# Attention: the gated share of each row on POOL, from reciprocals that DVE writes to SBUF first in its step

## What was changed

DVE takes the reciprocals of the row sums as the first operation of its step, no longer between the maxima and the subtraction, and writes them to a tile in SBUF instead of a spare strip of a PSUM bank. The product with the gate moves from DVE to POOL, where it is the first operation of the step. DVE's outputs wait for it as before, by the same semaphore.

```diff
+    inv = [m.sb(f"inv{b}", [P, 4, 2]) for b in two]
...
+            def weigh(i, s):
+                i, s = duo(i, s)
+                sb, t, b = s // DUOS_S, s % DUOS_S // DUOS_T, s // 2 % 2
+                if s % DUOS_S == 1:
+                    pool.wait_ge(gate_in[sb], 32 * (i + 1))
+                pool.wait_ge(inverted[b], use(i, s, 4) + 1)
+                pool.nop(nofuse=True)
+                pool.tensor_tensor(share[b][:, :, :], inv[b][:, :, :],
+                                   gate[sb][:, t, :].unsqueeze(1).to_broadcast([P, 4, 2]),
+                                   ALU.mult).then_inc(shared[b], 1)
+
             def step(i, s):
+                if exists(i, s):
+                    weigh(i, s + 1)
                 if exists(i, s + 4):
                     for n in (4, 5):
                         if by(s + n) == BY_POOL:
...
-                dve.reciprocal(inverse(b), sums[:, :, :, HD]).then_inc(inverted[b], 1)
-
-            def weigh(i, s):
-                sb, t, b, n, _ = bank_of(i, s)
-                if s % DUOS_S == 1:
-                    dve.wait_ge(gate_in[sb], 32 * (i + 1))
-                dve.wait_ge(inverted[b], n + 1)
-
-                dve.tensor_tensor(share[b][:, :, :], inverse(b),
-                                  gate[sb][:, t, :].unsqueeze(1).to_broadcast([P, 4, 2]),
-                                  ALU.mult).then_inc(shared[b], 1)
+                dve.reciprocal(inv[b][:, :, :], sums[:, :, :, HD]).then_inc(inverted[b], 1)
...
             def step(i, s):
+                if exists(i, s):
+                    invert(i, s + 1)
                 if exists(i, s + 8):
                     maxima(i, s + 9)
                     maxima_global(i, s + 9)
-                if exists(i, s):
-                    invert(i, s + 1)
                 if exists(i, s + 8):
                     lower_global(i, s + 9)
-                if exists(i, s):
-                    weigh(i, s + 1)
                 if exists(i, s + 4) and by(s + 4) == BY_DVE:
                     low(i, s + 4)
```

More of the change, by code:

```diff
@@ L2035, in bank_of @@
                     "p (u g n) -> p u g n", u=4, g=2)
-            def inverse(b):
-                return psO[b][:, 8 * VW:8 * VW + 8].rearrange("p (u g) -> p u g", u=4)
             def invert(i, s):
```

## The program it belongs to

```python
local_mask = jnp.abs(idx[None, :] - idx[:, None]) <= W_LOCAL          # 64
scores = jnp.where(local_mask[None, None], einsum('bhqd,bhkd->bhqk', q, k) * scale, -jnp.inf)
attn_local = einsum('bhqk,bhkd->bhqd', softmax(scores), v)
attn_global = einsum('bhqg,bhgd->bhqd', softmax(einsum('bhqd,bhgd->bhqg', q, k_g) * scale), v_g)
gate = sigmoid(hidden_states @ Wg + bg)
out = (1.0 - gate) * attn_local + gate * attn_global                   # 16 heads of 16
```

## The kernel as it stood

| | before |
|---|---|
| time, median of 3 (lowest to highest) | 2879.56 us (2878.16 to 2884.45) |
| profiled execution: time / span | 2882.03 us / 2880.3 us |
| busy over the span | PE 2541.6, DVE 1702.2, POOL 1697.8, ACT 1597.8 us |
| busy in 1300 to 1700 us, all of it attention | DVE 387.86, ACT 359.25, PE 349.75, POOL 333.36 us |
| granted TensorE clock in that stretch | 1.00 |
| DVE's maxima (L2003) in that stretch | 136, so one step in 2.94 us |

### Profiler output for the unedited kernel

The page is one execution under the profiler, slowest core; times in us unless marked ns, Lnnn a source line. Parts: engine busy times, 40 slices in busy tenths (PEclk is TensorE's granted clock), DMA queues, the critical chain, the costliest instruction groups (busy, mean ns, idle before and its releaser), DMA issues. The chain is left out here.

```text
span 2880.3 us, 86837 instructions
## 1 busy us (share of the span) xinstructions
PE 2541.6 (88%) x26699; PEld 2160.5 (75%) x26700; DVE 1702.2 (59%) x4722; ACT 1597.8 (55%) x3504; POOL 1697.8 (59%) x1910
## 2 busy tenths in 40 slices
PE   6659999999998994888888888878849999999998
PEld 5438888888887553777777777746637888888887
DVE  7853333333333784999999999958833333333332
ACT  6734333444443563889898898846713433344443
POOL 6754445445454453888888888846735445445554
PEclk9659999999999997999999999989969999999999
DMA  9624444444444796444444444326514444444444
GB/s 260 221 58 74 77 77 73 75 77 76 75 77 72 186 227 135 95 94 93 99 96 98 96 95 101 85 94 205 171 35 76 76 77 76 73 75 77 75 77 70
DMA packets 583168, 291.65 MB, mean 101 GB/s; under 512 B 404360, under 2 KB 560650, under 8 KB 582796
## 3 DMA queue, kind: packets, MB, share of 16 engines
q1 hardware_dynamic: 510656, 208.20, 30.7%
q0 software_dynamic: 60992, 73.45, 16.7%
q10 hardware_dynamic: 11404, 8.66, 1.0%
HBM read 162.84 MB, written 98.97 MB: 91 GB/s over the span
## 5 line engine op out<-in xcount | busy, mean ns | idle before, releaser
L1210 DVE SCALAR_TENSOR_TENSOR ffn_hT<-ffn_psH,ffn_hT 128x512 f16<-128x512 f32 x544 | 375.8, 691 | 886.1 <-ACT ffn_hT L1172 886.1
L1118 PE MATMUL ffn_psH<-ffn_xT,const_w 128*128 128x256 f16 x6528 | 740.1, 274 | 10.4 <-DMA ffn_xT<-ffn_parts 10.4
L1132 PE MATMUL ffn_psY<-const_w,ffn_hT 128*128 x6528 | 737.9, 273 | 8.1 <-DVE ffn_hT L1210 8.0
L1118 PEld LDWEIGHTS ffn_psH<-ffn_xT,const_w 128*128 x6528 | 641.1, 98 | 87.9 <-issue 11.4
L1132 PEld LDWEIGHTS ffn_psY<-const_w,ffn_hT 128*128 128x128 f16 x6528 | 639.5, 98 | 84.3 <-issue 9.5
L1181 ACT ACTIVATE ffn_y<-ffn_psY,ffn_entry 128x256 f32<-128x256 f32 x272 | 114.2, 471 | 651.7 <-PE ffn_psY L1132 638.1
L1172 ACT ACTIVATE ffn_hT<-ffn_psH 128x512 f16<-128x512 f32 x544 | 324.4, 597 | 219.5 <-PE ffn_psH L1118 215.3
L1954 ACT ACTIVATE att_prob<-att_psS,att_shift 128x192 f32<-128x192 f32 x1024 | 347.9, 423 | 82.3 <-DVE att_probG L2018 80.6
L1740 POOL TENSOR_TENSOR att_probT<-att_prob,att_probT 128x512 f16<-128x512 f32 x320 | 371.1, 1160 | 25.6
L422 POOL DMA_INDIRECT scratch_list<-route_entry,route_slot_i x256 | 246.0, 961 | 107.2 <-issue 88.3
L1890 PE MATMUL att_psT<-const_ident,att_prob 128*128 128x128 f32 x1536 | 264.1, 286 | 47.2 <-DVE att_probT L2025 41.5
(11 more groups left out here) (203 smaller groups left out, 4114.1 us busy)
## 6 DMA issues: line engine op xcount, KB each, us to landing
att_k<-scratch_ks SPq DMA_DIRECT2D x192, 96.0 KB
route_w<-in_L_ffn_W SPq DMA_DIRECT2D x16, 1024.0 KB, 7.1
att_v<-scratch_vs SPq DMA_DIRECT2D x32, 408.0 KB, 3.3
scratch_vs<-qkv_vrow SPq DMA_DIRECT2D x16, 544.0 KB, 8.1
att_v<-scratch_vs SPq DMA_DIRECT2D x32, 272.0 KB, 3.8
att_v<-scratch_vs SPq DMA_DIRECT2D x64, 136.0 KB, 3.6
route_x<-in_L_attn_hidden_states SPq DMA_DIRECT2D x16, 512.0 KB, 8.8
scratch_acc<-in_L_attn_hidden_states SPq DMA_DIRECT2D x16, 512.0 KB
```

Source lines behind the costliest of these rows:

```text
L1118: ins = pe.matmul(psH[f2][:, f * SLOTS:(f + 1) * SLOTS], w1[:, wh, k * FFN + col:k * FFN + col + P], xT[b][:, xh, k, :], start=(k == 0 and ...
L1132: ins = pe.matmul(psY[b][:, h * D:(h + 1) * D], hT[b][hh][:, f, h * P:(h + 1) * P], w2[:, wh, f * D:(f + 1) * D], start=(f == 0 and (wh, h ...
L1210: dve.scalar_tensor_tensor(hT[b][1][:, 2 * f2:2 * f2 + 2, :].rearrange("p f n -> p (f n)"), psH[f2][:, :], 0.0, hT[b][0][:, 2 * f2:2 * f2 ...
```

## Measured

Run time went up by 0.56%.

The kernel after takes 2896.92 us (median of 6, 2891.59 to 2901.10) against 2879.88 us before (median of 6, 2878.16 to 2884.45): ratio 1.0056, 95% interval 1.0041 to 1.0071, so 17.0 us slower. The profiled execution is one of the faster ones, 2892.61 us.

What follows compares the result with a forecast made beforehand. DVE was taken to set the attention loop's pace. Per four steps, about 0.35 us of wait less 0.25 saved plus a little lost slack made 0.13 us, over 64 rounds 8 us: 2888 us, range 2862 to 2906.

Steps and rivals of the forecast that it cites:

- The wait at the new hand-over: Attention loop, step after POOL's double split: DVE's output product would wait for POOL's share; the other three steps find POOL in time.
- The size of that wait: Share follows POOL's sum, ending 1511.68 us against DVE's product start at 1511.67; 0.3 to 0.4 us late, about 0.35 per round.
- a faster DVE pulls POOL along in part: POOL's double split begins when ACT delivers, and ACT follows DVE's earlier step, so POOL would come earlier only in part.
- POOL as the second engine: Attention loop: DVE sets the pace, busy 387.86 of 400 us; POOL is second, with one long stretch every four steps.
- DVE's saving: Attention loop: 0.05 us less per step with a DVE split, 0.1 us in the one without, 0.25 us per four steps.
- The time: Whole kernel: 0.13 us more per four steps over 64 rounds, 8 us, giving 2888 us; slower had a chance of 0.50.
- a little lost slack: Last term of the sum per four steps, added to about 0.35 - 0.25 to make 0.13 us.

## Looking back

### Why the prediction was right, and which of its terms were not

The main cause of the measured loss: DVE's output product waits in each round of four steps for a share that POOL makes too late in its own order. DVE saves 0.25 us a round by the change (11.80 to 11.55 us, measured with the product left out and nothing to wait for), and the wait puts 0.46 us back: 12.01 us. Over the 64 rounds the difference of 0.21 us is 13 us; the attention grew from 751.2 to 763.5 us.

- *The wait at the new hand-over: right.* The prediction said that DVE's output product would wait for POOL's share in one step of four, the one after POOL splits two tiles in a row, as the share there stands behind both splits and the sum. The wait is found in 33 of 33 rounds of a stretch of 400 us, and nowhere else in a round. With the share moved ahead of the sum in POOL's order, and no other change, the round fell from 12.01 to 11.75 us and the time from 2896.92 to 2874.56 us, a little under the kernel before.
- *The size of that wait, 0.3 to 0.4 us, 0.35 us in the sum: too small; 0.46 us were measured.* It was taken as the length of the share alone, at no more than 0.32 us, behind a sum that ended just when DVE began its product. The share took only 0.20 us and its signal 0.04 us. What was left out is that DVE, having saved its 0.25 us, comes to the product that much earlier while POOL doesn't: its splits begin when ACT has delivered, and run without a gap from there to the share (1499.45 to 1503.52 us). POOL's sum ended at 1503.37 us, when DVE could have begun at 1503.10. So 0.27 + 0.20 us, less small overlaps, make 0.46 us. The prediction said that a faster DVE pulls POOL along in part; in this step it did not.
- *POOL as the second engine: a misreading.* In 1300 to 1700 us of the kernel before ACT was busy for 359.25 us and TensorE for 349.75 us, POOL for 333.36 us. What made DVE wait was the place of the share behind POOL's double split and sum, not POOL's load: with the same load and the share ahead of the sum, 0.18 us of the wait stays and the loss is gone.
- *DVE's saving, 0.25 us a round: right in its sum, wrong in its parts, so the sum was luck.* Its errors cancelled. It was forecast as 0.05 us in each of the three steps with a DVE split and 0.1 us in the one without; the steps became 0.03 and 0.16 us shorter. The prediction expected to save 0.12 us between the maxima and the subtraction once the reciprocal is out of the way (its own figures, 0.57 - 0.41, make 0.16). The change saved 0.03 us there, 0.57 to 0.54 from start to start: the subtraction starts 0.12 to 0.13 us after the maxima end even when nothing stands between them, as the kernel makes it wait for their result, and the reciprocal had stood in that gap almost free. In its place the reciprocal at the head was cheaper than thought: 0.13 us to the next start, and the maxima 0.05 us quicker behind it. So moving the reciprocal cost DVE some 0.04 us a step (0.13 - 0.05 - 0.03), and all of the saving came from the product: 0.07 us in a step with a DVE split, and 0.19 us in the one without, where the product had held up the outputs. That step fell from 2.60 to 2.44 us. Its lines before the change, and then after it:

```profile
1508.06 0.42 DVE L2018 TENSOR_TENSOR att_probG<-att_psS,att_peak 128x256 f32<-128x256 f32 x1
1508.40 0.15 DVE L2052 TENSOR_TENSOR att_share<-att_psO,att_gate 128x8 f32<-128x8 f32 x1
1508.59 0.59 DVE L2062 TENSOR_TENSOR att_parts<-att_psO,att_share 64x128 f32<-64x128 f32 x2
```

```profile
1499.72 0.42 DVE L2032 TENSOR_TENSOR att_probG<-att_psS,att_peak 128x256 f32<-128x256 f32 x1
1500.06 0.58 DVE L2063 TENSOR_TENSOR att_parts<-att_psO,att_share 64x128 f32<-64x128 f32 x2
```

- *The time: the right side, half the size.* 2888 us was forecast, 8 us over the kernel before, and 2896.92 us, 17 us over it, were measured. The rounds account for 12 to 13 us: 0.46 - 0.25 = 0.21 us each instead of the forecast 0.13. The forecast's last term, 0.03 us of "a little lost slack", had no row behind it, and the round adds up without it. The profiled execution shows no more than that (10.6 us in all, 12.3 us in the attention). The six executions spread from 2891.59 to 2901.10 us, and what adds the last 4 to 5 us to their median isn't in this trace; it stays open. The same is left over when the share is put ahead of the sum: the medians differ by 22 us, the attention by 16.9 us.

### What to carry to other kernels

Moving a small operation off the engine that sets the pace pays only if the other engine can answer on time: look at where the receiver stands when the result is wanted, in its longest step, and put the small operation ahead of work that can wait. Here the change makes the kernel 0.56% slower with the multiplication behind POOL's sum and 0.17% faster (0.07 to 0.26%) with it ahead. And an instruction that stands in a gap which a neighbour's result leaves anyway is almost free; taking it out saved 0.03 us here, not its 0.21 us.

### What the runs showed of the hardware that was not expected

**A DVE product of two SBUF tiles waits for POOL.** With the product back on DVE and both its operands in SBUF, 8 numbers per partition took 0.15 to 1.17 us, median 0.35, and in the 192 of 256 cases above 0.2 us it ended 0.02 to 0.03 us after the POOL operation that was running. With the reciprocals in PSUM and nothing else changed it took 0.15 to 0.17 us throughout. All 256 products together took 114.8 against 39.8 us. The kernel took 2961.86 against 2931.01 us, a smaller difference, as the reciprocal into PSUM costs more at its own place (next paragraph). The Trainium skill, SBUF — State Buffer, section "SBUF: two separate sides", says that a DVE operation with two SBUF inputs and a GpSimd operation that reads SBUF (GpSimd is POOL) take a shared pair of ports in turn, each for its whole instruction. The trace agrees: 1.09 us behind a subtraction of 1.16 us that had begun 0.09 us earlier. It also tells what the change bought with POOL's product: with the reciprocals in SBUF, DVE could not have made it at the old price.

**The maxima overlapped a reciprocal into SBUF and not one into PSUM.** At the head of DVE's step, the maxima started 0.25 us after a reciprocal into PSUM (0.22 us long) and 0.13 us after one into SBUF (0.21 us long), and took 0.96 and 0.91 us. It is so in each step of 1300 to 1700 us of two kernels with the product on DVE that differ in this target alone: 0.25 us in 126 steps, 0.12 to 0.13 us in 121. The operation ahead of both wrote rows 64 to 127 of an SBUF tile. The Trainium skill, VectorE: DVE Perf Modes, section "Two Vector instructions with no wait between them", gives, as a model, a rule by which an instruction is held until the earlier ones are done when its output begins in another quadrant of partitions than the last output into the same memory. By it the maxima, which write SBUF from row 0, are held behind the reciprocal into PSUM, and not behind the one into SBUF, which has already gone back to row 0. Both numbers agree with it; no run here varied the rows alone.
